# Largest value over the partitions by two TensorE transposes and a VectorE maximum, and eight buffers for exponentials

### What does this kernel compute?

```python
def fq_sym(x, bits=8):            # for q, k and v, each over the whole tensor
    qmax = 127.0
    delta = jnp.maximum(jnp.max(jnp.abs(x)), 1e-08) / qmax
    return jnp.clip(jnp.round(x / delta), -qmax - 1.0, qmax) * delta

def fq_zero(w, bits=8):           # for the softmax probabilities
    delta = jnp.maximum(jnp.max(w), 1e-08) / 255.0
    return jnp.clip(jnp.round(w / delta), 0.0, 255.0) * delta

def attention(x, ctx, Wq, Wk, Wv, Wo, bo, heads):     # heads = 20, dh = 16
    q, k, v = fq_sym(x @ Wq), fq_sym(ctx @ Wk), fq_sym(ctx @ Wv)
    scores = jnp.einsum('bhnd,bhmd->bhnm', q, k) * dh ** (-0.5)
    w = fq_zero(softmax(scores))
    return einsum('bhnm,bhmd->bhnd', w, v) @ Wo + bo

# block 2:
h = attention(layer_norm(x), layer_norm(x), ...); x = x + h    # self, 1024 keys
h = attention(layer_norm(x), ctx, ...);           x = x + h    # cross, 64 keys
x = x + geglu_ff(layer_norm(x), Wff1, bff1, Wff2, bff2)
```

### Which lines change?

At the four places GpSimd's reduction over partitions is replaced. A new helper, `AllLargest`, lets TensorE transpose the n columns into n rows in PSUM, VectorE take the maximum of each row and copy it to a row of 128 equal values, and TensorE transpose these back, so that each partition has the n values in PSUM. A fifth reduction, of the context, is left as it is. The PSUM tile of `row_maxima` is made by its caller and lent to `qkv_steps`. `RowsBack`, the buffers of the exponentials, gets eight buffers in place of four; all eight loads are issued in `probability_step`, and the loop that issued the last four in `rounded_values` is gone.

```diff
@@ -661,21 +661,21 @@
 
 def deltas(nc, st, absmax, n, delta, inv, name=""):
 
-    most, all_most = st.sb(name + "most", [P, n]), st.sb(name + "all_most", [P, n])
-    step, whole = st.sem(name + "step"), st.sem(name + "whole")
+    most, step = st.sb(name + "most", [P, n]), st.sem(name + "step")
+    whole = AllLargest(nc, st, n, st.ps(name + "ps_most", [P, 512]), name)
     with nc.Block() as block:
         @block.vector
         def _(dve):
             dve.tensor_reduce(most[:], absmax, AX_X, ALU.max).then_inc(step, 1)
-            dve.wait_ge(whole, 1)
-            dve.tensor_scalar(delta, all_most[:], 1e-8, 1.0 / QMAX, ALU.max, ALU.mult).then_inc(step, 1)
+            whole.reduce(dve)
+            dve.tensor_scalar(delta, whole.result, 1e-8, 1.0 / QMAX, ALU.max, ALU.mult).then_inc(step, 1)
             dve.wait_ge(step, 2)
             dve.reciprocal(inv, delta)
 
-        @block.gpsimd
-        def _(pool):
-            pool.wait_ge(step, 1)
-            pool.partition_all_reduce(all_most[:], most[:], P, RMAX).then_inc(whole, 1)
+        @block.tensor
+        def _(pe):
+            pe.wait_ge(step, 1)
+            whole.turn(pe, most[:])
 
 
 class QkvWeights:
@@ -825,13 +825,38 @@
                         copy(s, k)
 
 
-def qkv_steps(nc, st, absmax, small, inv, mult):
-
-
-
-    most, three, all_three = st.sb("most", [P, QKC + 1]), st.sb("three", [P, 3]), st.sb("all_three", [P, 3])
+class AllLargest:
+
+
+
+
+    def __init__(self, nc, st, n, bank, name=""):
+        self.nc, self.n = nc, n
+        self.tops, self.rows = st.sb(name + "tops_row", [n, 1]), st.sb(name + "tops_rows", [n, P])
+        self.rowed, self.topped, self.spread, self.done = (st.sem(name + s) for s in ("rowed", "topped", "spread", "done"))
+        self.turned, self.result = bank[0:n, 0:P], bank[:, P:P + n]
+
+    def turn(self, pe, columns):
+        self.nc.tensor.transpose(self.turned, columns, self.nc.ident[:]).then_inc(self.rowed, 1)
+        pe.wait_ge(self.spread, 1)
+        self.nc.tensor.transpose(self.result, self.rows[:], self.nc.ident[0:self.n, 0:self.n]).then_inc(self.done, 1)
+
+    def reduce(self, dve):
+        dve.wait_ge(self.rowed, 1)
+        dve.tensor_reduce(self.tops[:], self.turned, AX_X, ALU.max).then_inc(self.topped, 1)
+        dve.wait_ge(self.topped, 1)
+        dve.tensor_copy(self.rows[:], self.tops[:].broadcast_to([self.n, P])).then_inc(self.spread, 1)
+        dve.wait_ge(self.done, 1)
+
+
+def qkv_steps(nc, st, absmax, small, inv, mult, bank):
+
+
+
+    most, three = st.sb("most", [P, QKC + 1]), st.sb("three", [P, 3])
+    whole = AllLargest(nc, st, 3, bank)
     delta, inverse = small[:, 8:11], small[:, 11:14]
-    step, whole = st.sem("step"), st.sem("whole")
+    step = st.sem("step")
     low, high = slice(0, 64), slice(64, P)
     with nc.Block() as block:
         @block.vector
@@ -841,9 +866,9 @@
             for rows, i, cols in ((low, 0, slice(0, 3)), (high, 0, slice(0, 2)), (low, 1, slice(3, 5)), (high, 1, slice(2, 5)),
                                   (slice(0, P), 2, slice(5, 6))):
                 dve.tensor_reduce(three[rows, i:i + 1], most[rows, cols], AX_X, ALU.max).then_inc(step, 1)
-            dve.wait_ge(whole, 1)
-            dve.tensor_scalar(delta, all_three[:], 1e-8, 1.0 / QMAX, ALU.max, ALU.mult).then_inc(step, 1)
             dve.memset(mult, 1.0).then_inc(step, 1)
+            whole.reduce(dve)
+            dve.tensor_scalar(delta, whole.result, 1e-8, 1.0 / QMAX, ALU.max, ALU.mult).then_inc(step, 1)
             dve.wait_ge(step, 8)
             dve.reciprocal(inverse, delta).then_inc(step, 1)
             dve.tensor_tensor(small[:, 0:1], delta[:, 0:1], delta[:, 1:2], ALU.mult).then_inc(step, 1)
@@ -854,10 +879,10 @@
                 if i == 0:
                     dve.tensor_scalar(mult[rows, cols], small[rows, 0:1].broadcast_to([64, n]), float(DH) ** -0.5, None, ALU.mult)
 
-        @block.gpsimd
-        def _(pool):
-            pool.wait_ge(step, 6)
-            pool.partition_all_reduce(all_three[:], three[:], P, RMAX).then_inc(whole, 1)
+        @block.tensor
+        def _(pe):
+            pe.wait_ge(step, 6)
+            whole.turn(pe, three[:])
 
 
 def load_stack(sp, stack, first, parts, g, loaded):
@@ -888,7 +913,7 @@
     return [[arena.sb([P, GH, S], BF16) for j in range(2)] for _ in range(2)]
 
 
-def row_maxima(nc, st, qk, inv, mult, parts, vall, vq, vinv, ntops, sums):
+def row_maxima(nc, st, qk, inv, mult, parts, vall, vq, vinv, ntops, sums, ps):
 
 
 
@@ -901,7 +926,6 @@
     first_stage, spare = stage[:, 1], st.sb("spare", [P, S])
     VP = 4
     v_scaled = spare[:, 0:H * TB * DH // VP]
-    ps = st.ps("ps_rows", [P, 4, S])
     loaded = [st.sem(f"m_loaded{j}") for j in range(2)]
     scored, topped, exped, first_step, step, chunk_made = (st.sem("m_" + s) for s in (
         "scored", "topped", "exped", "first_step", "step", "chunk_made"))
@@ -1020,20 +1044,16 @@
 
 
 
-    lbias, zscale, inv_step, p_step, p_max = (small[:, i:i + 1] for i in (3, 4, 5, 6, 7))
+    lbias, zscale, inv_step, p_step = (small[:, i:i + 1] for i in (3, 4, 5, 6))
     least, logs, rest = st.sb("least", [P, 2]), st.sb("logs", [P, BH * TB]), st.sb("rest", [P, BH * TB])
     parts = [st.sb(f"part{i}", [P, BH * TB], BF16) for i in range(3)]
     A5 = BH * TB // P
     rows = st.sb("rows", [P, 3, A5, P], BF16)
     ps = st.ps("ps_rowsT", [P, 3, 1024], BF16)
-    found, whole, logged, stepped, split, turned, copied, stored = (st.sem("r_" + s) for s in (
-        "found", "whole", "logged", "stepped", "split", "turned", "copied", "stored"))
+    most = AllLargest(nc, st, 1, st.ps("ps_most", [P, 512]), "r_")
+    found, logged, stepped, split, turned, copied, stored = (st.sem("r_" + s) for s in (
+        "found", "logged", "stepped", "split", "turned", "copied", "stored"))
     with nc.Block() as block:
-        @block.gpsimd
-        def _(pool):
-            pool.wait_ge(found, 2)
-            pool.partition_all_reduce(p_max, least[:, 1:2], P, RMAX).then_inc(whole, 1)
-
         @block.scalar
         def _(act):
             act.activation(logs[:], sums[:], ACT.Ln).then_inc(logged, 1)
@@ -1047,8 +1067,8 @@
             dve.tensor_reduce(least[:, 0:1], sums[:], AX_X, ALU.min).then_inc(found, 1)
             dve.wait_ge(found, 1)
             dve.reciprocal(least[:, 1:2], least[:, 0:1]).then_inc(found, 1)
-            dve.wait_ge(whole, 1)
-            dve.tensor_scalar(p_step, p_max, 1e-8, 1.0 / WMAX, ALU.max, ALU.mult).then_inc(stepped, 1)
+            most.reduce(dve)
+            dve.tensor_scalar(p_step, most.result, 1e-8, 1.0 / WMAX, ALU.max, ALU.mult).then_inc(stepped, 1)
             dve.wait_ge(stepped, 1)
             dve.reciprocal(inv_step, p_step).then_inc(stepped, 1)
             dve.tensor_tensor(zscale, p_step, small[:, 10:11], ALU.mult)
@@ -1067,6 +1087,8 @@
 
         @block.tensor
         def _(pe):
+            pe.wait_ge(found, 2)
+            most.turn(pe, least[:, 1:2])
             for i in range(3):
                 pe.wait_ge(split, 2 * i + 2)
                 for a in range(A5):
@@ -1570,8 +1592,9 @@
         with Stage(nc, "s1r") as rst:
             ntops, sums = rst.sb("ntops", [P, BH * TB]), rst.sb("sums", [P, BH * TB])
             with Stage(nc, "s1m") as st:
-                qkv_steps(nc, st, absmax[:], small, inv[:], mult[:])
-                row_maxima(nc, st, qk, inv, mult, Pd, vall, vq, small[:, 13:14], ntops, sums)
+                ps_rows = st.ps("ps_rows", [P, 4, S])
+                qkv_steps(nc, st, absmax[:], small, inv[:], mult[:], ps_rows[:, 0, :])
+                row_maxima(nc, st, qk, inv, mult, Pd, vall, vq, small[:, 13:14], ntops, sums, ps_rows)
             with Stage(nc, "s1s") as st:
                 shift_rows(nc, st, sums, ntops, small, Cd)
         with Stage(nc, "s1a") as st:
@@ -1587,8 +1610,9 @@
 
 
 
-    zscale, inv_step, p_step, p_max = (small[:, i:i + 1] for i in (1, 5, 6, 7))
-    least, found, whole = st.sb("least", [P, 2]), st.sem("p_found"), st.sem("p_whole")
+    zscale, inv_step, p_step = (small[:, i:i + 1] for i in (1, 5, 6))
+    least, found = st.sb("least", [P, 2]), st.sem("p_found")
+    most = AllLargest(nc, st, 1, st.ps("ps_most", [P, 512]), "p_")
     own = sums[:, 0:TB]
     with nc.Block() as block:
         @block.sync
@@ -1601,18 +1625,18 @@
             dve.wait_ge(found, 1)
             dve.reciprocal(least[:, 1:2], least[:, 0:1]).then_inc(found, 1)
             dve.reciprocal(own, own).then_inc(found, 1)
-            dve.wait_ge(whole, 1)
-            dve.tensor_scalar(p_step, p_max, 1e-8, 1.0 / WMAX, ALU.max, ALU.mult).then_inc(found, 1)
+            most.reduce(dve)
+            dve.tensor_scalar(p_step, most.result, 1e-8, 1.0 / WMAX, ALU.max, ALU.mult).then_inc(found, 1)
             dve.wait_ge(found, 4)
             dve.reciprocal(inv_step, p_step).then_inc(found, 1)
             dve.tensor_tensor(zscale, p_step, dv, ALU.mult)
             dve.wait_ge(found, 5)
```

(15 more changed lines are left out.)

### What does the profiler show before the change?

How to read it: one execution, slowest core, us unless ns; L and a number is a source line. 1 busy time by engine, 2 the same in 40 slices (tenths; PEclk the granted TensorE clock), 3 DMA queues, 4 the chain that set the end, 5 groups by cost and what they waited for, 6 DMA issues and landing times. The chain is left out here.

```text
span 2608.7 us, 26204 instructions; the slowest of 8 cores (2592.2 to 2608.7 us)
## 1 busy us (share of the span) xinstructions
PE 2167.0 (83%) x8414; PEld 786.8 (30%) x8414; DVE 1872.5 (72%) x2698; ACT 1729.3 (66%) x2622; POOL 403.4 (15%) x389
## 2 busy tenths in 40 slices
PE   6989939999999999959899899986438988986796
PEld 4657721111111111112234343334013352222343
DVE  1973329999999999967899899985873123773414
ACT  2224419999999999979989999990953102562202
POOL 0210032111111340010010100101960013011001
PEclk8999965555555555579999999998558998897798
DMA  5121021221211221122222222210233005203000
GB/s 154 51 79 38 1 51 31 49 41 29 49 28 29 52 41 26 23 54 39 38 34 34 50 38 54 34 26 20 81 92 95 0 1 100 50 13 99 16 0 10
DMA packets 61791, 113.96 MB, mean 44 GB/s; under 512 B 14492, under 2 KB 46300, under 8 KB 56636
## 3 DMA queue, kind: packets, MB, share of 16 engines
q1 hardware_dynamic: 61656, 112.31, 20.3%
HBM read 78.22 MB, written 26.12 MB: 40 GB/s over the span
## 5 line engine op out<-in xcount | busy, mean ns | idle before, releaser
L973 PE MATMUL s1m_ps_rows<-s1m_mks,s1m_mqs 48*128 48x512 bf16 x1280 | 659.0, 617 | 103.5 <-DMA s1m_mks<-ints 39.5
L984 DVE TENSOR_REDUCE s1r_ntops<-s1m_ps_rows 128x1 f32<-128x1024 f32 x640 | 724.1, 1212 | 23.2 <-PE s1m_ps_rows L973 23.2
L990 ACT ACTIVATE s1m_ps_rows<-s1m_ps_rows,s1r_ntops 128x1024 f32<-128x1024 f32 x640 | 698.3, 1091 | 28.8 <-DVE s1r_ntops L984 28.8
L1363 ACT ACTIVATE s1a_w<-s1a_ps_keys 128x1024 f32<-128x1024 f32 x640 | 594.7, 1101 | 26.6 <-PE s1a_ps_keys L1261 21.6
L1378 DVE TENSOR_SCALAR s1a_wq<-s1a_w 128x1024 bf16<-128x1024 f32 x640 | 436.1, 708 | 71.2 <-ACT s1a_w L1363 68.1
L1261 PE MATMUL s1a_ps_keys<-s_arena 128*128 128x512 bf16 x1280 | 373.9, 386 | 26.0 <-ACT s1a_w L1363 16.2
L973 PEld LDWEIGHTS s1m_ps_rows<-s1m_mks,s1m_mqs 48*128 48x128 bf16 x1280 | 83.0, 108 | 679.0 <-ACT s1m_ps_rows L990 617.2
L1275 PE MATMUL s1a_ps_z<-s1a_wq,s1a_vs 128*32 128x512 bf16 x1280 | 128.1, 391 | 34.1 <-DVE s1a_zs L1384 21.3
L1261 PEld LDWEIGHTS s1a_ps_keys<-s_arena 128*128 128x128 bf16 x1280 | 91.8, 98 | 182.2 <-ACT s1a_w L1363 99.9
L2703 DVE TENSOR_REDUCE s2a_halves<-s2a_ps_m 128x1 f32<-128x512 f32 x160 | 102.1, 686 | 47.7 <-PE s2a_ps_m L2590 46.9
L990 ACT ACTIVATION_READ_ACCUMULATOR s1m_ps_rows<-s1m_ps_rows,s1r_ntops 128x1 f32 x640 | 124.3, 194 | 0.0
(11 more groups left out here) (300 smaller groups left out, 2899.5 us busy)
## 6 DMA issues: line engine op xcount, KB each, us to landing
s_arena<-ints SPq DMA_DIRECT2D x120, 128.0 KB, 10.5
ints<-s1m_stage SPq DMA_DIRECT2D x12, 768.0 KB, 6.9
s1m_mqs<-ints SPq DMA_DIRECT2D x60, 128.0 KB, 3.8
s1m_mks<-ints SPq DMA_DIRECT2D x60, 128.0 KB, 5.6
s1x_X<-in_x_dram SPq DMA_DIRECT2D x4, 1280.0 KB, 12.3
x<-s1x_X SPq DMA_DIRECT2D x4, 1280.0 KB, 10.2
s_arena<-s1a_zs SPq DMA_DIRECT2D x80, 64.0 KB, 2.3
exps<-k1s_e SPq DMA_DIRECT2D x8, 640.0 KB, 3.0
```

The lines of the kernel that those rows point to most:

```text
L973: last = nc.tensor.matmul(ps[:, m % 4, c * 512:(c + 1) * 512], qs[n % 2][:, h, t * P:(t + 1) * P], ks[n % 2][:, h, c * 512:(c + 1) * 512], ...
L984: dve.tensor_reduce(ntops[:, m:m + 1], ps[:, m % 4, :], AX_X, ALU.max, negate=True).then_inc(topped, 1)
L990: act.activation(ps[:, m % 4, :], ps[:, m % 4, :], ACT.Exp, bias=ntops[:, m:m + 1], accum_out=sums[:, m:m + 1]).then_inc(exped, 1)
L1363: act.activation(w[:, n % 4, :], ps_s[:, n % SB, :], ACT.Exp).then_inc(exped, 1)
```

### How long did it take before?

| | |
|---|---|
| time, median of 3 runs | 2615.58 us (2612.58 to 2618.04) |
| time of the profiled execution | 2610.52 us |
| its span | 2608.7 us |
| spans of the eight cores | 2592.2 to 2608.7 us |
| mean granted TensorE clock of the cores | 0.78 to 0.787 |
| busy: TensorE matmul | 2167.0 us (83%) |
| busy: VectorE | 1872.5 us (72%) |
| busy: ScalarE | 1729.3 us (66%) |
| busy: GpSimd | 403.4 us (15%) |

### What happened to the run time?

Faster: a run takes 0.75% less time than it did.

The changed kernel takes 0.9925 of the time of the kernel before, 95% interval 0.9901 to 0.9949: 19.6 us less of 2615.7 us (13 to 26 us by the interval), so about 2596 us. The profiled execution took 2593.76 us. Executions in which one die, or both, ran slower at a lower clock are left out on both sides of every ratio here.

A forecast was written before the change was run, and what follows sets the result against it. The prediction saw four places where every engine stands still while VectorE waits for GpSimd's partition reduction. Its terms, 11.9 - 0.5 + 1 = 12.4 us off 2615.6 us, gave a forecast of 2603 us, range 2595 to 2610 us.

The forecast's parts named there:

- The three waits of VectorE: First three replaced places: VectorE's waits of 16.4 us become about 1.5 us each, giving back 11.9 us.
- In three of them the wait ended last and nothing ran beside it that the next stage needs: First three places: VectorE idle 4.81, 5.34 and 6.22 us for GpSimd's 0.38 us reduction, with nothing needed next running beside it.
- The fourth place: Longest wait, 7.49 us, but TensorE waits on the bias load behind eight loads: 0 to 2 us saved, say 1 us.
- The double buffering brings nothing to the later tiles: Fourth place: eight buffers save nothing on later tiles, where VectorE followed TensorE.
- 0.5 us for more semaphores to clear at the stage ends: Stage ends: clearing a few more semaphores takes perhaps 0.5 us, subtracted from the saving.
- The way to slower: Crowded queue lands the bias some 10 us later, cold TensorE at each place: about 2622 us; slower by over 0.2%, chance 0.04.

### Why was the prediction right in its direction, and where its sum was off?

Forecast were 12.4 us off and 2603 us, with a range of 2595 to 2610; measured were 19.6 us off, about 2596 us, at the lower edge of the range. That it still lies inside is in part luck: two terms were missed with opposite signs, 10.4 us too little in one place and 5.3 us too much in another.

The main cause: a GpSimd reduction over 128 partitions cost time on both sides of its 0.38 us, and the change, which finds the same value by two TensorE transposes and a VectorE maximum, took that time off the path. It does so at four places: ahead of the row maxima, of the self-attention, of the cross-attention's exponentials and of the rounding of its probabilities; at the fourth it also issues eight loads of exponentials ahead of the bias in place of four. With one such reduction, used by nobody, put in front of GpSimd's first work of the exponentials' stage, that stage went from 101.7 to 115.2 us: 6.0 us passed before the reduction started, 7.4 us after it ended. Of the saving, 3.6 + 4.0 + 4.9 = 12.5 us are VectorE's waits at the first three places, and 3.6 + 6.8 = 10.4 us are GpSimd's late return behind the first and the third.

- **The three waits of VectorE, forecast to give 11.9 us.** Right: 12.5 us. The chain of transpose, maximum, copy and transpose took 1.3 us, with 1.5 estimated; the transposes were 0.37 and 0.26 us, and a TensorE that had stood still for 5 us was not slow to start.
- **"In three of them the wait ended last and nothing ran beside it that the next stage needs".** This is the step that failed. It took the price of the reduction to lie ahead of VectorE's next instruction. Behind the reduction GpSimd stood still for another 7.65 us at the third place and 8.54 us at the first, most of it with its inputs ready (7.2 and 6.9 us), and the row showed no engine that it waited for ("issue"). At the third place everything hangs on GpSimd's first scaling: 6.8 us were saved there. At the first, it prepares chunks that the row maxima load: 3.6 us. With the first place alone put back, the row maxima took 756.3 us again in place of 752.4. At the second place the next ordinary instruction of GpSimd comes 11.4 us after the reduction, with a new stage, and nothing was saved behind it.
- **The fourth place, forecast to give 1 us.** Wrong in sign: it cost 4.3 us. The mechanism was named, the size was off: the eight loads ahead of the bias, on which TensorE waits, were put at 2 us each (0.655 MB, so 328 GB/s), and the bias so at 17 us into the stage. It came at 22.5: up to then the DMA engines moved 5.87 to 6.32 MB at a mean of 240 to 297 GB/s. With four buffers and the transposes kept, the bias landed 8.0 to 13.3 us after its issue in place of 14.8 to 17.8 (eight cores each), and the stretch to the feed-forward took 56.6 us in place of 64.6. So here the transposes gave 3.7 us and the eight buffers took 8.0. That kernel took 0.9887 of the time before. With the eight buffers alone, put into the kernel before, it was 5.2 us slower (ratio 1.002). With eight buffers and the output weights and bias issued ahead of them, TensorE started 12.9 us into the stage, but the stretch still took 60.7 us, as the first exponentials then came late (first tile weighted at 9.5 us, with four buffers at 4.6).
- **"The double buffering brings nothing to the later tiles".** Right: with four buffers the stretch from TensorE's first transpose to the feed-forward took 41.2 us, with eight 41.9.
- **0.5 us for more semaphores to clear at the stage ends.** No run isolates it. The stretch from the second place to the self-attention, with a stage end and no replaced reduction in it, grew by 0.3 us.
- **The way to slower: the bias lands some 10 us later, and TensorE's first instruction after standing still takes several microseconds.** The first half took place, with 5 us and not 10. The second did not: after 5.38 to 14.51 us of standing still the first transpose took 0.37 us.

The Trainium skill, page "GPSIMD Engine Reference", section "Instruction dispatch", states that the first call to a freshly loaded GpSimd function pays a load of its code of about 6 us, which no instruction in the profile shows. The trace agrees for the part ahead: 5.6 us from the configuring instruction at 350.7 to the reduction at 356.3. By that sentence alone the price would be 6 us; the part behind was measured here as 6.7 to 9.4 us (all cores, first and third place and the unused reduction), and the reason for it is not shown. That ordinary functions must be loaded back would fit, but it is only argued.

The Trainium skill, page "DMA: Bandwidth & Descriptors", section "Queues, rings and completion order", states that descriptors are consumed in the order of the ring on each DMA engine, from a queue that belongs to the issuing engine. The runs agree: the bias, issued by the same engine behind eight loads, landed after 15.7 us, and with its issue moved ahead of them after 5.9 to 7.1 us, when TensorE no longer waited for it.

### What carries over to other kernels?

A rare GpSimd function between ordinary ones is priced from the gap ahead of it and the gap behind it, and the second is found on GpSimd's own next instruction, not on the engine that waited for the result; for a handful of values over partitions two small transposes and a maximum took 1.3 us against 13.5 us by which one reduction lengthened a stage. A deeper prefetch is not free even where memory allows it: what stands behind it in the queue and is needed first (here a bias of 160 KB) decides when the stage starts. Issuing the bias first only moved the wait to the exponentials. So two halves of a change are timed apart.

### What was not expected of the hardware?

- GpSimd stood still after a reduction over partitions for 6.7 to 9.4 us (all cores) before its next ordinary instruction, longer than the 5.6 to 6.0 us ahead of it on the slowest cores. Where a new stage began 11.4 us after the reduction, the next instruction started with it: the time behind seems to pass whether or not something is waiting.
- The part ahead was longer with loads in flight: from the start of the stage to the step it took 6.3 us with none (the second place), 10.0 us with four loads of 640 KB and 13.1 us with eight (the fourth place, same instructions ahead; medians of eight cores).
- Eight load issues one behind the other kept the issuing engine busy for 3.9 to 5.6 us (four: 1.9 to 3.2 us), and on the slowest core, with 5.28 us, the next block started only 2.15 us after VectorE was done with this one.
